# Softmax sums gathered as one row per head, inverted in 128x64, and spread through DRAM

## The diff under test

SyncE now fetches one of each head's 16 equal rows of sums and folds its 1024 values over 16 partitions of 64, so that a pair's sums fill 128x64. VectorE inverts this. SyncE stores it to DRAM, waits for the store, and loads it back into `sums` [128, 1024] with each head's line repeated on 16 partitions; GpSimd waits for that load. `sums` has one buffer, so the load also waits for the weighing of the pair before. Until the first load, the same tile is the scratch of the weight quantisation.

```diff
--- before.py
+++ after.py
@@ -165,6 +165,7 @@
         ident = sbuf(outer, "ident", [P, P])
         identb = sbuf(outer, "identb", [P, P], BF16)
         pqk = nc.dram_tensor("qk_parts", [2, PARTS, DK, P, T], F32, kind="Internal").ap()
+        inverses = nc.dram_tensor("softmax_inverses", [UNITS // 2, 2 * HG, SEQ], F32, kind="Internal").ap()
 
         early = outer.enter_context(ExitStack())
         ssi = StateSpaceInputs(sbuf, early, a_in, bm_in, cm_in, dm_in)
@@ -175,17 +176,28 @@
                 V = sbuf(st, "V", [P, NT + KT, D])
                 slot = lambda b: V[:, KT * b:KT * (b + 1)].rearrange("p k n -> p (k n)").rearrange("p (d n) -> p d n", d=DK)
                 heads_moved, inverted, weighed = sem("heads_moved"), sem("sums_inverted"), sem("heads_weighed")
+                inverses_stored, sums_spread = sem("inverses_stored"), sem("sums_spread")
+                packed = sbuf(st, "packed_sums", [P, 2, 2 * HG * SEQ // P])
 
                 def invert_sums(dve, pair):
 
 
                     dve.wait_ge(heads_moved, 16 * 2 * HG * 2 * (pair + 1))
-                    nc.vector.reciprocal(sums[:, pair % 2], sums[:, pair % 2]).then_inc(inverted, 1)
+                    nc.vector.reciprocal(packed[:, pair % 2], packed[:, pair % 2]).then_inc(inverted, 1)
+
+                def spread_inverses(sp, pair):
+                    sp.wait_ge(inverted, pair + 1)
+                    sp.dma_start(inverses[pair].rearrange("h (r n) -> (h r) n", r=HD), packed[:, pair % 2]).then_inc(inverses_stored, 16)
+                    sp.wait_ge(inverses_stored, 16 * (pair + 1))
+                    if pair >= 1:
+                        sp.wait_ge(weighed, pair)
+                    line = inverses[pair]
+                    sp.dma_start(sums[:], bass.AP(tensor=line.tensor, offset=line.offset, ap=[[SEQ, 2 * HG], [0, HD], [1, SEQ]])).then_inc(sums_spread, 16)
 
                 def weigh_heads(pool, pair):
-                    pool.wait_ge(inverted, pair + 1)
+                    pool.wait_ge(sums_spread, 16 * (pair + 1))
                     w = slot(pair // 2)[:, pair % 2]
-                    nc.gpsimd.tensor_tensor(w, w, sums[:, pair % 2], op=ALU.mult).then_inc(weighed, 1)
+                    nc.gpsimd.tensor_tensor(w, w, sums[:], op=ALU.mult).then_inc(weighed, 1)
                 KQ = [sbuf(st, f"KQ{r}", [P, 2, HR, SEQ], F32R) for r in range(2)]
                 kq_loaded = [sem(f"kq_loaded{r}") for r in range(RING)]
 
@@ -396,14 +408,14 @@
                             chunks(pe, body)
 
 
-                sums = sbuf(st, "sums", [P, 2, SEQ])
+                sums = sbuf(st, "sums", [P, SEQ])
                 ffw.load_buffers(sbuf, st, sem)
                 ffw.inputs = fastb_in, by_k(wfc_in), by_k(wproj_in), by_k(u_in), v_in, gate_in, by_k(wo_in)
                 with ExitStack() as s2:
-                    attention(nc, sem, s2, sbuf, ps, KQ, kq_loaded, load_qk, V, slot, sums, heads_moved, weighed, invert_sums, weigh_heads, ffw)
-
-
-                output_projection(nc, sem, sbuf, ps, X, slot, weighed, invert_sums, weigh_heads, ident, ffw)
+                    attention(nc, sem, s2, sbuf, ps, KQ, kq_loaded, load_qk, V, slot, sums, packed, heads_moved, weighed, invert_sums, spread_inverses, weigh_heads, ffw)
+
+
+                output_projection(nc, sem, sbuf, ps, X, slot, weighed, invert_sums, spread_inverses, weigh_heads, ident, ffw)
 
 
             reuse_sems()
@@ -481,7 +493,7 @@
             step(nc.gpsimd.tensor_tensor(w, up, w, op=ALU.subtract))
 
 
-def output_projection(nc, sem, sbuf, ps, X, slot, weighed, invert_sums, weigh_heads, ident, ffw):
+def output_projection(nc, sem, sbuf, ps, X, slot, weighed, invert_sums, spread_inverses, weigh_heads, ident, ffw):
 
     wfT, wpT, pscale, wf, wp, u, fb, v, gate, sc = ffw.wfT, ffw.wpT, ffw.pscale, ffw.wf, ffw.wp, ffw.u, ffw.fb, ffw.v, ffw.gate, ffw.sc
     with ExitStack() as s0:
@@ -498,6 +510,10 @@
         O_BANK = (0, 2)
 
         with nc.Block() as block:
+            @block.sync
+            def _(sp):
+                spread_inverses(sp, UNITS // 2 - 1)
+
             @block.gpsimd
             def _(pool):
                 weigh_heads(pool, UNITS // 2 - 1)
@@ -1782,14 +1798,14 @@
                         nc.vector.tensor_tensor(chunk, chunk, flat(second[:, c % 2]), op=ALU.add).then_inc(added, 1)
 
 
-def attention(nc, sem, stack, sbuf, ps, KQ, kq_loaded, load_qk, V, slot, sums, heads_moved, weighed, invert_sums, weigh_heads, ffw):
+def attention(nc, sem, stack, sbuf, ps, KQ, kq_loaded, load_qk, V, slot, sums, packed, heads_moved, weighed, invert_sums, spread_inverses, weigh_heads, ffw):
 
 
 
 
 
     KQ.append(sbuf(stack, f"KQ{RING - 1}", [P, 2, HR, SEQ], F32R))
-    kept = sums[:, 1]
+    kept = sums
     PR = sbuf(stack, "PR", [P, 2, HG, BANK])
     VO = sbuf(stack, "VO", [P, 2, KT, HG, 2 * HD])
     OT = sbuf(stack, "OT", [P, SEQ])
@@ -1913,14 +1929,11 @@
                 sp.wait_ge(ot_kept, 2 * (u + 1))
                 b, g = u // UPB, u % UPB
                 pair = u // 2
-                if u == 2:
-                    sp.wait_ge(vo_ready, 3)
-                if u % 2 == 0 and pair >= 2:
-                    sp.wait_ge(weighed, pair - 1)
                 for h in range(HG):
                     to = HALF * (g % 2) + HD * h
+                    one = 2 * HD * h + HD
                     sp.dma_start(slot(b)[to:to + HD, g // 2], OT[2 * HD * h:2 * HD * h + HD, :]).then_inc(heads_moved, 16)
-                    sp.dma_start(sums[to:to + HD, pair % 2], OT[2 * HD * h + HD:2 * HD * (h + 1), :]).then_inc(heads_moved, 16)
+                    sp.dma_start(packed[to:to + HD, pair % 2], OT[one:one + 1, :].rearrange("a (r n) -> a r n", r=HD)).then_inc(heads_moved, 16)
 
             ffw.load(sp)
             rows(0)
@@ -1934,6 +1947,10 @@
                     heads(u - 1)
                 if u + 1 < UNITS:
                     rows(u + 1)
+                if u == 2:
+                    sp.wait_ge(vo_ready, 3)
+                if u > 0 and u % 2 == 0:
+                    spread_inverses(sp, u // 2 - 1)
             heads(UNITS - 1)
 
         @block.tensor
```

## What the kernel has to compute

```python
attn = (jnp.einsum('bhqc,bhkc->bhqk', q1, k_eff1) + jnp.einsum('bhqc,bhkc->bhqk', q2, k_eff2)) * scale
attn = jax.nn.softmax(attn, axis=-1)
out = jnp.einsum('bhqk,bhkd->bhqd', attn, v)
out = out.transpose(0, 2, 1, 3).reshape(Bx, Tx, Dx)
return out @ Wo
```

## Baseline

| | before |
|---|---|
| time, median of 3 runs | 1972.26 us (1967.81 to 1976.93) |
| span of the profiled execution | 1962.7 us |
| mean granted TensorE clock | 0.907 of full speed |
| TensorE / VectorE / ScalarE / GpSimd busy | 1658.6 / 1263.2 / 985.2 / 432.3 us |
| score maxima, L1829 on VectorE | 512 x 1217 ns |
| exponentials, L1868 on ScalarE | 1024 x 603 ns |
| inversion of the sums, L183 on VectorE | 8 x 6542 ns (median) |
| weighing of the heads, L188 on GpSimd | 8 x 2382 ns (median) |

### Its profile

One profiled execution on the slowest core, in us unless ns is written; L12 is line 12 of the kernel. 1 busy time (PEld: TensorE's weight loads), 2 busy tenths in 40 slices (PEclk: granted clock), 3 DMA queues, 4 the chain that ended last, 5 costly groups with the idle time before them and its releaser, 6 DMA issues. The chain is left out here.

```text
span 1962.7 us, 33263 instructions
## 1 busy us (share of the span) xinstructions
PE 1658.6 (85%) x10504; PEld 1111.0 (57%) x10506; DVE 1263.2 (64%) x2121; ACT 985.2 (50%) x2005; POOL 432.3 (22%) x568
## 2 busy tenths in 40 slices
PE   5949989898989898987789976999978459999990
PEld 4813333333333333323678875888976259988880
DVE  6648998898989898940568867555556752222224
ACT  3412877686868686865044422434322235555442
POOL 3026000000000000000102126212212156565550
PEclk9955999899999898988889988999988669999995
DMA  5762333333333242200000001223113912212117
GB/s 188 206 166 33 44 44 44 44 45 44 45 44 54 37 67 36 40 10 13 9 4 1 1 12 44 56 74 86 44 44 97 333 68 67 67 64 66 62 64 264
DMA packets 115337, 134.03 MB, mean 68 GB/s; under 512 B 24788, under 2 KB 89320, under 8 KB 115112
## 3 DMA queue, kind: packets, MB, share of 16 engines
q1 hardware_dynamic: 102472, 107.07, 24.6%
q0 software_dynamic: 7584, 20.72, 3.3%
q10 hardware_dynamic: 5184, 4.98, 0.7%
HBM read 88.04 MB, written 35.78 MB: 63 GB/s over the span
## 5 line engine op out<-in xcount | busy, mean ns | idle before, releaser
L1829 DVE TENSOR_REDUCE mx<-ps 128x1 f32<-128x1024 f32 x512 | 602.5, 1217 | 78.4 <-PE ps L1950 78.0
L1868 ACT ACTIVATE PR<-ps 128x512 f32<-128x512 f32 x1024 | 533.9, 603 | 233.7 <-PE ps L1989 233.6
L1950 PE MATMUL ps<-KQ 48*128 48x512 f32 x1024 | 431.5, 503 | 72.1 <-DVE mx L1829 48.7
L1989 PE MATMUL ps<-KQ 50*128 50x512 f32 x1024 | 386.9, 460 | 23.7 <-ACT PR L1868 10.1
L1989 PEld LDWEIGHTS ps<-KQ 50*128 50x128 f32 x1024 | 177.2, 192 | 342.1 <-ACT PR L1868 294.3
L1974 PE MATMUL ps<-PR,VO 128*32 128x512 f32 x2048 | 285.7, 631 | 1.9
L1950 PEld LDWEIGHTS ps<-KQ 48*128 48x128 f32 x1024 | 183.5, 203 | 124.2 <-DVE mx L1829 85.2
L1721 PEld LDWEIGHTS ps<-e_xinT,e_w 128*128 128x128 f32 x1264 | 157.8, 196 | 5.9 <-issue 1.8
L1721 PE MATMUL ps<-e_xinT,e_w 128*128 128x128 f32 x1264 | 158.5, 280 | 1.1 <-ACT e_xinT L1653 1.1
L1711 PE MATMUL ps<-eW,e_hiddenT 128*128 x632 | 154.9, 388 | 2.2 <-issue 1.1
L1888 POOL COPY VO<-V 128x512 f32<-128x512 f32 x16 | 9.8, 615 | 620.1 <-PE ps L1974 619.9
(11 more groups left out here) (274 smaller groups left out, 2241.8 us busy)
## 6 DMA issues: line engine op xcount, KB each, us to landing
KQ<-qk_parts SPq DMA_DIRECT2D x192, 128.0 KB, 5.8
qk_parts<-parts SPq DMA_DIRECT2D x8, 2048.0 KB
TB<-toeplitz_lines SPq DMA_DIRECT2D x32, 512.0 KB, 6.0
eW<-in_L_ffn_W SPq DMA_DIRECT2D x16, 512.0 KB, 7.1
eW<-in_L_ffn_W SPq DMA_DIRECT2D x8, 1024.0 KB, 12.2
e_got<-expert_outputs SPq DMA_DIRECT2D x16, 512.0 KB, 9.7
X<-in_L_attn_x SPq DMA_DIRECT2D x8, 512.0 KB, 4.7
V<-OT SPq DMA_DIRECT2D x64, 64.0 KB, 7.7
```

Source lines behind the costliest of these rows:

```text
L1829: nc.vector.tensor_reduce(mx[:, u % RING, h * QT + q:h * QT + q + 1], ps[:, b:b + 2].rearrange("p a n -> p (a n)"), AX, ALU.max, negate=Tr ...
L1868: nc.scalar.activation(PR[:, kt % 2, h], ps[:, st_bank(u, s)], ACT.Exp).then_inc(exp_done, 1)
L1950: made = nc.tensor.matmul(ps[:, max_bank(u, t) + k], kq[half(h, KROWS), 1, h % HR, q * P:(q + 1) * P], kq[half(h, KROWS), 0, h % HR, k * B ...
L1989: nc.tensor.matmul(ps[:, st_bank(u, s)], kq[half(h, AROWS), 0, h % HR, kt * P:(kt + 1) * P], kq[half(h, AROWS), 1, h % HR, qc * BANK:(qc + ...
```

## Timing with the edit

Faster: a run takes 3.5% less time than it did.

| | before | after |
|---|---|---|
| time, median | 1972.58 us (4 runs, 1967.81 to 1976.93) | 1901.77 us (4 runs, 1897.99 to 1902.30) |
| ratio, 95% interval | | 0.9648 (0.9618 to 0.9678) |
| span of the profiled execution | 1962.7 us | 1895.5 us |
| mean granted TensorE clock | 0.907 | 0.926 |
| inversion on VectorE | 8 x 6542 ns | 8 x 543 ns |

The kernel is 70.8 us faster by the medians and 67.2 us by the spans. The forecast was 1919 us, 1910 to 1931 us.

What follows compares the result with a forecast made beforehand. The prediction took attention's lockstep of TensorE, VectorE and ScalarE as the bound, with reciprocals stopping TensorE: 54.5 - 2.9 + 1.8 = 53.4 us saved, so 1919 us, range 1910 to 1931 us.

Steps and rivals of the forecast that it cites:

- The stop is set by TensorE's lead of two tiles over the reductions, 6.04 us each: In attention, a 6.54 us reciprocal between two reductions stops TensorE, only two tiles ahead, seven times, 42.3 us in all.
- One reciprocal costs 7.78 us, seven of them 54.5 us: In attention, a unit with a reciprocal takes 49.70 us, the next without one 41.92 us; seven such differences cost 54.5 us.
- The narrow reciprocal takes 0.41 us, and all of it is charged, 2.9 us in all: On VectorE in attention, 64 columns instead of 1024 take 6.54 / 16 = 0.41 us; seven charged in full, 2.9 us.
- The pause of 1.77 us in the output projection goes: In the output projection, the eighth reciprocal delays the additions that free banks; TensorE's 1.77 us wait disappears, counted as 1.8.
- Store, landing and spreading load stay off the path: On SyncE and GpSimd, the added transfers cost nothing on the path; in the output projection the round trip lands in time.
- The strongest way to the other side, SyncE held for 18 us per pair: On SyncE's queue, store and load delay maxima rows or head moves: 126 us added, about 2044 us; chance of slower 0.03.

## Looking back

### Why the direction was right and the size too small

**The main cause of the measured outcome: seven times in attention, a VectorE reciprocal of 6.54 us stood between two reductions for which TensorE was waiting, 42.3 us in all, and with each stop the clock fell to half for microseconds, which cost 18.2 us more. The change makes the reciprocal 0.54 us long.** Shown from both sides: the old kernel with only 64 of 1024 columns inverted, and none of the new moves, took 1901.2 us, against 1901.8 us for the changed kernel; the changed kernel with a reciprocal of 960 columns put back behind the small one took 1967.1 us, against 1968.8 us for the kernel before. The one-row gather, the trip through DRAM and the single buffer neither win nor lose time that can be seen (attention's units behind the first take 588.0 us with them and 587.8 us without); they are the way by which the inversion becomes small.

Point by point:

- *The stop is set by TensorE's lead of two tiles over the reductions, 6.04 us each.* Right. TensorE waited 42.3 us in seven stops before, and from 200 to 870 us not at all on the maxima after. The lead hides little of a long reciprocal: 0.50 us of 6.54 us, and with 512 columns 0.48 us of 3.34 us.
- *One reciprocal costs 7.78 us, seven of them 54.5 us.* This is the step that failed, in its size: it took one unit for all seven, and that unit was the cheapest. By the loads of the maxima rows, which SyncE issues once per unit, the seven units with a reciprocal took 49.90, 51.31, 49.70, 49.81, 51.32, 51.36 and 51.34 us before, and 42.01 to 42.04 us after. Together this is 354.74 - 294.21 = 60.5 us, 8.6 us each. They differ because the clock stays low for different times behind a stop: 4.9, 8.7, 4.3, 4.8, 8.6, 10.9 and 9.1 us in the same order (the 10.9 us reach into the unit behind, which took 42.71 us). Of the 60.5 us, 42.3 are stops; the other 18.2 are what the low clock costs, as the table below shows.
- *The narrow reciprocal takes 0.41 us, and all of it is charged, 2.9 us in all.* It takes 0.54 us. But units with it are only 0.06 us longer than units without, 0.4 us in all; VectorE idles 0.25 us per two reductions. These 0.4 us are already inside the 60.5 us, so the charge was an error of about 2.5 us to the same side.
- *The pause of 1.77 us in the output projection goes.* Right: from the last load of maxima rows to the feed-forward's first load it was 115.29 us before and 113.70 us after, 1.6 us less.
- *Store, landing and spreading load stay off the path.* Right. In attention the pair of transfers is issued within 2.2 us, and SyncE then has 6 us to spare. In the output projection the trip took 8.2 us from the end of the reciprocal to the start of the weighing, and the weighing ended about 8 us before it was needed.
- *The strongest way to the other side, SyncE held for 18 us per pair.* It did not come: the store landed 1.5 us after its issue, and SyncE does not wait for the landing of the load.

What half clock costs can be read from TensorE in the kernel before, a full-clock and a half-clock step of two tiles:

```profile
373.42 1.07 PE L1974 MATMUL ps<-PR,VO 128*32 128x512 f32 x8
...
376.03 1.06 PE L1974 MATMUL ps<-PR,VO 128*32 128x512 f32 x8
...
385.19 1.93 PE L1974 MATMUL ps<-PR,VO 128*32 128x512 f32 x8
...
389.25 1.93 PE L1974 MATMUL ps<-PR,VO 128*32 128x512 f32 x8
```

A step takes 376.03 - 373.42 = 2.61 us at full clock and 389.25 - 385.19 = 4.06 us at half, so a microsecond at half clock loses (4.06 - 2.61) / 4.06 = 0.36 us, an estimate from these rows. The half-clock time behind the stops is added up from the granted clock in stretches of half a microsecond. "Measured" is how much longer attention's units behind the first were than the changed kernel's 588.0 us:

| kernel (its profiled execution) | stops | half clock behind them | stops + 0.36 x half clock | measured |
|---|---|---|---|---|
| before, 1024 columns | 42.3 us | 51.4 us | 60.8 us | 61.0 us |
| changed, 960-column reciprocal put back | 43.6 us | 80.7 us | 72.7 us | 72.5 us |
| before with 512 columns | 20.0 us | 63.2 us | 42.8 us | 41.9 us |

The kernels without a long reciprocal between reductions have none of this: their granted clock is 1.00 from 200 to 790 us.

The forecast took 53.4 us off; the medians differ by 70.8 us. With the two sizes mended the sum is 60.5 + 1.6 = 62.1 us, which is 8.7 us of the missing 17.4 us. The spans of the two profiled executions differ by 67.2 us, 5.1 us more. These are 2.6 us before attention, 3.1 us in the first unit, 0.5 us in the other units without a reciprocal, less 1.1 us after the output projection. None of them is shown to come from the change. The 3.1 us are again the clock, which starts attention at half: it came back to full some 21 us into the changed kernel's first unit, and some 30 us into that of the kernel before, of the old kernel with 64 columns and of the changed kernel with the wide reciprocal put back (first units of 42.89 us against 45.96, 45.97 and 45.86 us). Both this stretch and the one ahead of it lie before the changed kernel's first new transfer, at 224.4 us, and its first reciprocal, at 278.9 us. The 2.6 us before attention have no cause shown: the kernel with all the new moves and the wide reciprocal started attention at 163.5 us, the changed kernel at 161.8 us and the kernel before at 164.4 us. The old kernel with 64 columns shows the sum without that luck: its profiled execution is 62.0 us shorter than before's, 61.2 us of them in attention.

The last 3.6 us lie between the profiled executions and the medians. The changed kernel's three other runs had spans of 1898.8 to 1900.4 us, against the profiled 1895.5 us. The kernel before was counted from an execution of 1962.7 us, which is on the short side: 13 further runs had spans of 1957.5 to 1975.4 us, the middle one 1966.9 us. The median of the kernel before is itself 1972.6 us in one set of runs and 1968.8 us in the other. So what the stops cost in the median run is likely more than the 60.5 us of this trace. The kernels with wide reciprocals spread over 17 to 19 us from run to run (13 and 10 runs), those with narrow ones or pieces over 3 to 5 us (4 runs each). The low stretches vary enough for this: 51.4 and 80.7 us behind almost equal stops, by the table. And among the 13 runs of the kernel before, the four shortest have a mean granted clock of 0.909 to 0.911 and the three longest 0.899 to 0.901; where in these runs the clock was low is not known.

Why cutting the length in half is not enough was seen with 512 columns: stops of 2.9 us, 20.0 us in all, still came with 21.9 us of other loss, and the time was 1943.6 us (one run). All 1024 columns, cut for attention's reductions into pieces of 64 columns, took 1913.3 us, with a granted clock of 1.00 from 200 to 790 us. So about four fifths of the gain could be had without changing any move (55.5 us, against 67.0 us of the changed kernel's 1901.8 us to the same 1968.8 us).

The Trainium skill, "TensorE: Matmul & The Clock Gate", Part 1: The HAM clock gate, says that "the default state is throttled, and activity releases the throttle", with 1.2 and 2.4 GHz as the two states. This case's traces agree on the two states: windows behind the stops show 0.50 and 0.51, windows of undisturbed units 1.00. They agree on the direction too, as the clock fell with pauses of TensorE (6.04 us, 2.86 us) and came back while it was busy, in one case only after 16.57 us of work without a gap.

### What to carry to other kernels

When engines run in lockstep, weigh an extra instruction against the idle time of its engine, not against the tiles of lead: here the lead was two tiles of 1.3 us, but all but 0.5 us of a reciprocal of 6.54 or 3.34 us was paid. Look in the list of TensorE's waits for few and long ones. Price such a stop by comparing all periods with it to all periods without it, and more than one execution where there are several, since the clock behind the stop costs a varying amount on top. Then make the instruction short, by laying its data over all partitions or by cutting it into pieces near the engine's idle time; both removed the low clock along with the stop here, while halving it did not.

### What was not expected of the hardware

- The clock fell with stops of only 2.86 us, and once as late as 1.7 us behind the stop's end, with matmuls running. In the half-length kernel the stops made up 20.0 us of a loss of 41.9 us, in the kernel before 42.3 of 61.2 us: the low clock cost no less behind the short stops.
- Half clock can outlast the stop by much and by varying amounts: 4.3 to 10.9 us in the kernel before, and once 16.57 us in the changed kernel with the wide reciprocal put back, in all of which TensorE was busy.
- VectorE's reciprocal in f32 took 543 ns for 64 columns, 3341 ns for 512, 6095 ns for 960 and 6542 ns for 1024: (6542 - 543) / 960 = 6.25 ns per column, while a maximum over 1024 columns took 1.22 us in all.
- A reciprocal of 0.54 us added only 0.05 to 0.06 us to a unit when alone, and 0.06 to 0.08 us per piece when there was one behind every second reduction. The rows show where the rest went: VectorE's idle 0.25 us were gone, the records of neighbouring instructions overlapped by 0.08 us on either side of the piece, and two reductions took 2.28 us together where they take 2.36 us without it.
